# Layer 0's exponentials in other slots of ScalarE, layer 1's projection from ScalarE's copies

## What was changed

ScalarE does the exponentials of unit 0 in two halves: those of the first graph ahead of `move_qk`, those of the second graph behind `move_probsT`. Unit 2 moves from the slot `due(i, 5)` (behind `move_probsT`) to the slot `due(i, 4)` ahead of `move_qk`, and unit 3 from there to the end of the same slot. VectorE's reciprocals of units 2 and 3 and its row maximum of unit 3 move with them. In layer 1, TensorE makes the eight products with the high part of the input as soon as ScalarE has copied the transposed input out of `qk_bank`, and the four with the low part behind them; VectorE makes the low part from the copy `xT` in SBUF in place of the bank. The counts and sizes of the instructions stay as they were.

```diff
--- before.py
+++ after.py
@@ -552,9 +552,27 @@
 
             def project_qk(i):
                 layer, group = item(i)
-                parts = [("scores1", 0), ("scores1", P)] if layer == 1 else [(f"wqT{layer}", 0), (f"wkT{layer}", 0)]
                 pe.wait_ge(xT_lo_ready, after(i))
-                project(qk_bank, xT_hi[:, ring(i)], xT_lo[:, ring(i)], parts).then_inc(qk_in_psum, 1)
+                project(qk_bank, xT_hi[:, ring(i)], xT_lo[:, ring(i)],
+                        [(f"wqT{layer}", 0), (f"wkT{layer}", 0)]).then_inc(qk_in_psum, 1)
+
+            def project_fused(i):
+                layer, group = item(i)
+                hi, lo = xT_hi[:, ring(i)], xT_lo[:, ring(i)]
+
+                pe.wait_ge(xT_ready, group + 1)
+
+                for n in range(KD):
+                    for kd in range(KD):
+                        for w in (w_lo, w_hi):
+                            pe.matmul(qk_bank[:, n * G * N:(n + 1) * G * N], split(w, "scores1", kd, n * P, n * P + P),
+                                      flat(hi[:, kd]), start=n == 0 and kd == 0 and w is w_lo, stop=False)
+                pe.wait_ge(xT_lo_ready, after(i))
+                for n in range(KD):
+                    for kd in range(KD):
+                        mm = pe.matmul(qk_bank[:, n * G * N:(n + 1) * G * N], split(w_hi, "scores1", kd, n * P, n * P + P),
+                                       flat(lo[:, kd]), start=False, stop=n == KD - 1 and kd == KD - 1)
+                mm.then_inc(qk_in_psum, 1)
 
             def project_v(i, g):
                 layer, group = item(i)
@@ -615,7 +633,9 @@
                     project_k0(group)
                 if item(i - 2):
                     context(i - 2)
-                if item(i):
+                if item(i) and item(i)[0] == 1:
+                    project_fused(i)
+                elif item(i):
                     project_qk(i)
                 if (group := due(i, 9)) is not None:
                     project_v0(group)
@@ -669,14 +689,15 @@
                                        bias=col("bk0", ft))
                 m.then_inc(k0_ready, 1)
 
-            def exp0(group, j):
+            def exp0(group, j, graphs=range(G)):
                 act.wait_ge(negmax0_ready, after_unit(group, j))
-                for g in range(G):
+                for g in graphs:
                     for quad in range(QUADS):
                         e = act.activation(probs0[:, j, g, quad], scores0[:, j, g, quad], ACT.Exp, scale=-1.0,
                                            bias=negmax0[:, j, g, quad:quad + 1],
                                            accum_out=total0[:, j, g, quad:quad + 1])
-                e.then_inc(exp0_ready, 1)
+                if g == G - 1:
+                    e.then_inc(exp0_ready, 1)
 
             def move_probs0T(group, j):
                 act.wait_ge(probs0T_in_psum, after_unit(group, j))
@@ -759,12 +780,12 @@
                 if item(i - 1) and late_values(i - 1):
                     move_v(i - 1)
                 if (group := due(i, 6)) is not None:
-                    exp0(group, 0)
+                    exp0(group, 0, [0])
                 if (group := due(i, 5)) is not None:
                     exp0(group, 1)
                 if (group := due(i, 4)) is not None:
                     move_probs0T(group, 1)
-                    exp0(group, 3)
+                    exp0(group, 2)
                 if (group := due(i, 8)) is not None:
                     move_q0(group)
                 if (group := due(i, 7)) is not None:
@@ -773,8 +794,10 @@
                     move_qk(i)
                 if item(i - 1):
                     move_probsT(i - 1)
-                if (group := due(i, 5)) is not None:
-                    exp0(group, 2)
+                if (group := due(i, 6)) is not None:
+                    exp0(group, 0, [1])
+                if (group := due(i, 4)) is not None:
+                    exp0(group, 3)
                 if (group := due(i, 3)) is not None:
                     move_probs0T(group, 3)
                 if i == -5:
@@ -846,12 +869,13 @@
 
             def split_lo(i):
                 layer, group = item(i)
+                source = qk_bank[:, :]
                 if layer == 1:
-
                     dve.wait_ge(xT_ready, group + 1)
+                    source = flat3(xT[:, :])
                 else:
                     dve.wait_ge(xT_hi_ready, after(i))
-                dve.tensor_tensor(flat3(xT_lo[:, ring(i)]), qk_bank[:, :], flat3(xT_hi[:, ring(i)]).bitcast(F32),
+                dve.tensor_tensor(flat3(xT_lo[:, ring(i)]), source, flat3(xT_hi[:, ring(i)]).bitcast(F32),
                                   ALU.subtract).then_inc(xT_lo_ready, 1)
 
             def row_max(i):
@@ -965,8 +989,8 @@
                 if (group := due(i, 5)) is not None:
                     reciprocal0(group, 0)
                     row_max0(group, 2)
-                if (group := due(i, 4)) is not None:
-                    reciprocal0(group, 2)
+                if (group := due(i, 3)) is not None:
+                    reciprocal0(group, 3)
                 if item(i - 1) and item(i - 1)[0] == 1:
                     move_v1(i - 1)
                 if item(i - 2):
@@ -978,12 +1002,13 @@
                     row_max0(group, 1)
                 if (group := due(i, 5)) is not None:
                     reciprocal0(group, 1)
+                if (group := due(i, 4)) is not None:
+                    reciprocal0(group, 2)
                     row_max0(group, 3)
                 if (group := due(i, 9)) is not None:
                     move_v0(group)
                 if (group := due(i, 4)) is not None:
                     find_valid(group)
-                    reciprocal0(group, 3)
                 if (group := due(i, 8)) is not None:
                     make_mask(group)
                 if item(i - 2):
```

## The program it belongs to

```python
# layer 0, eight heads
q, k, v = x @ Wq + bq, x @ Wk + bk, x @ Wv + bv
scores = einsum('bnhd,bmhd->bhnm', q, k) * scale          # masked where adj == 0
x = layer_norm(softmax(scores) @ v @ Wo + bo + x)
# layer 1, one head, width 256, no biases in q and k
sc = (x @ Wq) @ (x @ Wk).T * scale                        # masked, softmax
x = layer_norm(x + softmax(sc) @ (x @ Wv) @ Wo + bo)
# layers 2 to 5, one head, width 128 for q and k
attn = softmax(mask((x @ Wq.T + bq) @ (x @ Wk.T + bk).T / scale))
x = layer_norm(x + attn @ x @ Wc.T)
```

## The kernel as it stood

| | before |
|---|---|
| median of 3 runs | 2371.49 us (2371.39 to 2374.79) |
| the profiled execution | 2373.87 us, span 2372.1 us |
| TensorE (PE) busy | 2259.9 us, 95% |
| VectorE (DVE) busy | 1783.3 us, 75% |
| ScalarE (ACT) busy | 1620.0 us, 68% |
| GpSimd (POOL) busy | 1794.9 us, 76% |
| chain that ended last | PE 80%, DVE 9%, ACT 7%, issue 2%, POOL 1% |
| ACT exponentials of layer 0 (L676) | 1024 of 128x128, 393 ns each |
| window 80 to 1200 us | PE busy 1089.63 of 1120 us, granted clock 1.00 |

### One profiled run, no edit

One profiled execution on the slowest core, in us unless ns is written; L12 is line 12 of the kernel. 1 busy time (PEld: TensorE's weight loads), 2 busy tenths in 40 slices (PEclk: granted clock), 3 DMA queues, 4 the chain that ended last, 5 costly groups with the idle time before them and its releaser, 6 DMA issues.

```text
span 2372.1 us, 59576 instructions
## 1 busy us (share of the span) xinstructions
PE 2259.9 (95%) x20624; PEld 2136.2 (90%) x20624; DVE 1783.3 (75%) x7734; ACT 1620.0 (68%) x5515; POOL 1794.9 (76%) x2399
## 2 busy tenths in 40 slices
PE   6899999999999999999999999999999999999985
PEld 5799999999999999999999999999999999999974
DVE  4777777777877877877877877877777777777864
ACT  5667767767767767767767767766766766767742
POOL 3368878878878878878878878878878878878751
PEclk9999999999999999999999999999999999999998
DMA  4000000100110000010010000000010010000000
GB/s 154 20 23 24 30 28 24 30 28 25 29 28 25 29 28 26 28 28 26 28 28 27 27 28 28 26 28 28 26 28 28 26 28 28 26 29 17 15 10 14
DMA packets 38747, 68.78 MB, mean 29 GB/s; under 512 B 4400, under 2 KB 12848, under 8 KB 37936
## 3 DMA queue, kind: packets, MB, share of 16 engines
q1 hardware_dynamic: 38448, 64.97, 9.0%
HBM read 48.18 MB, written 16.78 MB: 27 GB/s over the span
## 4 chain that ended last, share of the span: by engine, by line
PE 80%; DVE 9%; ACT 7%; issue 2%; POOL 1%; DMA 0%; POOLq 0%; SPq 0%; DVEq 0%
PE value_bank L450 17%; PE qk_bank L442 16%; PE context_bank L595 9%; PE unit_bank L450 7%; PE unit_bank L442 7%; PE qk_bank L549 7%; PE score_bank L579 5%; ACT probs L676 5%; PE unit_bank L506 4%; PE unit_bank L518 3%; DVE scores L820 2%; PE score_bank L576 2%; PE score_bank L586 2%; DVE xT_lo L854 2%; DVE scores L860 1%
## 5 line engine op out<-in xcount | busy, mean ns | idle before, releaser
L1046 POOL TENSOR_TENSOR x<-y,rows 128x512 f32<-128x512 f32 x305 | 392.0, 1285 | 188.9 <-DVE y L913 188.9
L698 ACT CAST xT_hi<-qk_bank 128x512 fp32r<-128x512 f32 x320 | 187.7, 587 | 399.8 <-PE qk_bank L549 399.6
L676 ACT ACTIVATE probs<-scores,negmax 128x128 f32<-128x128 f32 x1024 | 399.1, 393 | 88.6 <-DVE negmax L820 88.6
L913 DVE TENSOR_SCALAR y<-y,mv,rstd 128x256 f32<-128x256 f32 x730 | 304.2, 459 | 191.6 <-POOL rstd L1030 191.3
L442 PE MATMUL qk_bank<-xT_hi,w_lo 128*128 128x256 f32 x1280 | 411.5, 321 | 21.6 <-DVE xT_lo L854 21.3
L1054 POOL TENSOR_TENSOR x<-x,rows 128x512 f32<-128x512 f32 x305 | 393.8, 1291 | 19.2
L450 PE MATMUL value_bank<-w_lo,xT_hi 128*128 128x256 f32 x1280 | 394.4, 308 | 0.0
L442 PE MATMUL qk_bank<-xT_lo,w_hi 128*128 128x256 f32 x1280 | 363.5, 284 | 0.0
L442 PE MATMUL qk_bank<-xT_hi,w_hi 128*128 128x256 f32 x1280 | 362.1, 283 | 0.0
L450 PE MATMUL value_bank<-w_hi,xT_lo 128*128 128x256 f32 x1280 | 361.8, 283 | 0.0
L450 PE MATMUL value_bank<-w_hi,xT_hi 128*128 128x256 f32 x1280 | 361.0, 282 | 0.0
(11 more groups left out here) (93 smaller groups left out, 6503.3 us busy)
## 6 DMA issues: line engine op xcount, KB each, us to landing
x0T<-xT_in SPq DMA_DIRECT2D x64, 256.0 KB, 3.0
x<-x_in SPq DMA_DIRECT2D x64, 256.0 KB, 3.0
out<-x_out SPq DMA_DIRECT2D x64, 256.0 KB, 2.3
adj<-adj_in SPq DMA_DIRECT2D x64, 128.0 KB, 2.2
late_weights<-w_in SPq DMA_DIRECT2D x2, 1024.0 KB, 7.1
rows<-rows_in SPq DMA_DIRECT2D x1, 1792.0 KB, 11.7
probs0T<-w_in SPq DMA_DIRECT2D x4, 256.0 KB, 4.2
x<-w_in SPq DMA_DIRECT2D x1, 1024.0 KB, 13.2
```

Of the source, the lines that this page charges most:

```text
L676: e = act.activation(probs0[:, j, g, quad], scores0[:, j, g, quad], ACT.Exp, scale=-1.0, bias=negmax0[:, j, g, quad:quad + 1], accum_out=t ...
L913: m = dve.tensor_scalar(y[:, r, g], y[:, r, g], mv[:, r, g, 0:1], rstd[:, r, g:g + 1], ALU.subtract, ALU.mult)
L1046: pool.tensor_tensor(result(norm), y[:, NORM_AT[norm] % YS], row_of_each(f"gamma{layer}"), ALU.mult).then_inc(zg_ready, 1)
```

## Measured

The kernel now needs 1.2% more time.

The changed kernel took 2401.18 us (median of 4 runs, 2400.43 to 2402.51), beside 2372.53 us for the kernel before (4 runs). The ratio is 1.012, with a 95% interval of 1.0103 to 1.0138: 28.7 us slower.

The account below looks back on a forecast made before the run. TensorE, 95% busy, was taken to bound the kernel. Per period 0.6 (kT wait) + 0.1 (projection) - 0.15 (spread of periods, GpSimd) = about 0.55 us, times 63 periods, 35 us: 2336 us, range 2316 to 2354.

Parts of the forecast that it names:

- The step that failed: Layer 1's projection: starting it from ScalarE's copy takes away about 0.1 us of 1.54 us and covers the low part.
- The new wait for GpSimd: TensorE's transposes of unit 1: TensorE comes 0.6 to 0.7 us earlier, GpSimd does not; some 0.2 us of new wait.
- the 0.30 us that the forecast had read between the two: GpSimd ends unit 1's normalisation at 1212.80 us; TensorE's transposes of it start at 1213.10 us.
- The wait for kT: Before layer 1's input transposes: moves start 0.67 us earlier, GpSimd's x holds next; 0.6 us gained, 0.15 of 0.74 stays.
- the 16 waits of the matmuls there: Layer 1's low part: 21.3 us of waits in 16 places, mostly start and end, with little to be had.
- The way to the slow side: Unit 2's later exponential blocks GpSimd's in-order stream; later layers wait about 0.9 us a period against 0.7 gained, near 2384 us.

## Looking back

### Why the prediction was wrong

The forecast was 2336 us with a range of 2316 to 2354, faster; measured were 2401.18 us, slower.

- **Main cause.** Layer 1's low part is now made by VectorE from two SBUF tiles while GpSimd multiplies beside it. The subtraction then ends only 0.56 us after GpSimd's instruction, and takes 1572 ns in the median for 686 ns. VectorE's reciprocal behind it comes late, and GpSimd starts the normalisation of unit 0 2.00 us behind the start of that multiplication, 1.45 us before the change. GpSimd's work runs on from there with hardly a gap, and TensorE waits for its normalisation of unit 1: 57.0 us of such waits in all, 3.9 us before. With the exponentials moved and this operand left in PSUM the normalisation started 1.23 us behind the multiplication, and the kernel took 2352.0 us. With nothing but this operand changed in the kernel before, the time went from 2373.3 to 2408.3 us; there TensorE waited for the low part itself. With GpSimd idle at that moment the same subtraction took 690 ns.
- **The step that failed** was that starting layer 1's projection from ScalarE's copy would gain 0.1 us a period (five slots, 35.4 us before). The early start was priced and the subtraction's new source was not: it was taken, without a reason given, to cost what it cost from PSUM. With the early start and its new source alone the kernel took 2398.3 us, 25 us more than before, 0.4 us a period. The early start by itself was a gain: with the new source and no early start the kernel took 10 us longer still.
- **The new wait for GpSimd** was foreseen at the right instruction, the transposes of unit 1, but at 0.2 us a period, and the reason given was that TensorE comes 0.6 to 0.7 us earlier while GpSimd stays. With the 0.30 us that the forecast had read between the two, this would have been 0.3 to 0.4 us. But GpSimd did not stay. With the exponentials moved alone it ended unit 1's normalisation 8.96 us after its addition ahead of layer 1's transposes had started (1229.32 to 1238.28), before it was 9.27 us (1203.53 to 1212.80): most of the difference are the 0.17 us that it had waited for unit 0's reciprocal. Only 12.8 us of such waits of TensorE stood in that whole run, 10 in number. So the right instruction was in part luck. What made the wait was GpSimd, 0.55 us later than before and 0.77 us later than with the exponentials alone, which was not in the sum.
- **The wait for kT** held as a mechanism: 48.7 us fell to 3.3 us, and what holds the transposes next is GpSimd's x. TensorE's weight loads ahead of them stood idle for 0.91 us in a period before and 0.33 us with the exponentials moved alone, 0.58 us less beside the 0.6 us forecast. But that kernel gained 21.3 us, and 63 times 0.6 us are 38 us. The term left out was VectorE's low part, which did not come as much earlier as TensorE: the weight loads ahead of layer 1's projection stood idle for 0.49 us in place of 0.27 us. The forecast had counted the 16 waits of the matmuls there, 21.3 us, and not those of the weight loads ahead of them.
- **The gain was lost as well, not only outweighed.** Alone, the halves are worth -21.3 and +25.0 us, 3.7 us together; both at once cost 28.7 us. With both, the chain in the stretch ahead of unit 1's transposes belongs to GpSimd and VectorE, and TensorE's earlier arrival is only a longer wait at its end: 0.71 us there with both, 0.43 us with the projection's half alone. The periods of the two kernels are 35.74 and 35.73 us.
- **The way to the slow side** that the forecast named, unit 2's later exponential blocking GpSimd in its slot, was not what came up: with the exponentials moved alone the kernel ended 0.9% below before. Units 2 and 3 caused no repeated wait of TensorE that the profile shows.

The Trainium skill's page "SBUF — State Buffer", section "Who interferes with whom", states that a VectorE instruction with two SBUF inputs contends with a GpSimd instruction that reads SBUF, and that the one issued later is blocked until the other is through. This case's traces agree: 1572 ns beside GpSimd, 690 ns without, 686 ns with one input in PSUM. Where in the instruction VectorE is held can't be read off the records; they show only the ends, 0.54 to 0.56 us behind GpSimd's, which is less than the 0.69 us of a whole unhindered subtraction.

### What to carry to other kernels

Before an operand moves from PSUM to SBUF, look at what GpSimd does at that moment. The VectorE instruction that gained a second SBUF input here took 1572, 1231 or 690 ns in the median, by what GpSimd did beside it, so its cost is read from GpSimd's timeline and not from its own duration elsewhere. Off the longest engine such a delay still counts where a third engine waits in program order behind both; follow the in-order stream behind the slowed instruction until someone is found idle. When TensorE is made to arrive earlier at one place, look at the next inputs that it needs, and whether they come earlier too. Two changes that travel together should each be priced alone: here one gained 0.9% and the other lost 1.0%, and together the gain was gone.

### What the runs showed of the hardware

The end of the held instruction was fixed to GpSimd's and not to its own issue. Issued 0.26 us or 0.60 us behind the start of GpSimd's multiplication it took 1.58 us or 1.23 us, and in both cases ended about 0.55 us behind the end of the multiplication, less than the 0.69 us that it takes alone. This was so for 61 of the 64 subtractions from SBUF in each of three kernels (the changed one, the one with layer 1's part alone and the kernel before with only this operand changed). All 61 ended 0.54 to 0.56 us behind the multiplication, and the three that met none took 0.69 us.

The held time counts as busy in the profile, not as a wait. VectorE's busy time rose by 53.1 us (1783.3 to 1836.4 us), and the 64 subtractions at 1531 ns for 686 ns make 54 us. What shows the hold is a short least time beside a long median of one shape (686 and 1572 ns).

The effect seems not to be limited to two tensor inputs in SBUF. The pair of `tensor_scalar` instructions that normalises y has one tensor input in SBUF. In the changed kernel's timeline the pair takes 0.74 us where GpSimd has next to nothing to do (one instruction of 0.20 us), and 1.31 us beside a normalisation of GpSimd's that started at 1225.86:

```profile
1219.57 0.74 DVE L937 TENSOR_SCALAR y<-y,mv,rstd 128x256 f32<-128x256 f32 x2 [0.38 <-POOL rstd L1055]
...
1225.93 1.31 DVE L937 TENSOR_SCALAR y<-y,mv,rstd 128x256 f32<-128x256 f32 x2 [1.01 <-POOL rstd L1055]
```

Such a row stands in the trace of before too, beside GpSimd's normalisation from 1211.57 us, and would have been the hint that GpSimd holds VectorE up in this kernel:

```profile
1211.64 1.31 DVE L913 TENSOR_SCALAR y<-y,mv,rstd 128x256 f32<-128x256 f32 x2 [0.19 <-POOL rstd L1030]
```

In that trace all 60 pairs that ran beside a normalisation took 1.31 or 1.32 us, and all but one of the other 305 took 0.70 to 0.74 us; no run took GpSimd away from them. The mask, a `tensor_scalar` too, went from a mean of 582 to 806 ns between the two kernels, 652 ns with the exponentials moved alone and 766 ns with layer 1's part alone; no run isolated why.
